# First stage turned round: token groups resident, key and value weights loaded by head, values stored transposed

**Profile.** One profiled execution on the slowest core, in us unless ns is written; L12 is line 12 of the kernel. 1 busy time (PEld: TensorE's weight loads), 2 busy tenths in 40 slices (PEclk: granted clock), 3 DMA queues, 4 the chain that ended last, 5 costly groups with the idle time before them and its releaser, 6 DMA issues.

```text
span 4899.7 us, 88288 instructions; the slowest of 8 cores (4865.3 to 4899.7 us)
## 1 busy us (share of the span) xinstructions
PE 4603.8 (94%) x33525; PEld 2628.4 (54%) x34112; DVE 1200.1 (24%) x2320; ACT 2603.9 (53%) x2481; POOL 166.6 (3%) x238
## 2 busy tenths in 40 slices
PE   1899989799999999999989999999999999999898
PEld 0444434345555555555556666666666666666543
DVE  2555443003333333333230000030000120000210
ACT  1222220003444444444588888888888888888400
POOL 0000000000000000000000000000000000000011
PEclk9999999899999999999999999999999999999999
DMA  9688887844665655556387787854343544444655
GB/s 211 178 209 202 205 200 140 219 109 111 122 130 127 129 123 128 131 118 132 92 216 156 142 184 153 198 159 114 110 132 104 162 132 109 124 113 112 174 141 132
DMA packets 475412, 721.16 MB, mean 147 GB/s; under 512 B 175931, under 2 KB 358203, under 8 KB 447163
## 3 DMA queue, kind: packets, MB, share of 16 engines
q1 hardware_dynamic: 423405, 593.16, 43.7%
q0 software_dynamic: 33696, 117.46, 16.7%
q10 hardware_dynamic: 17904, 4.86, 0.8%
HBM read 607.22 MB, written 164.77 MB: 158 GB/s over the span
## 4 chain that ended last, share of the span: by engine, by line
PE 82%; DMA 7%; SPq 4%; DVE 3%; issue 2%; ACT 1%; ACTq 0%; DVEq 0%; POOL 0%; POOLq 0%
PE pO L359 19%; PE pF L322 18%; PE st L344 17%; PE pF L420 17%; PE st L284 4%; PE st L309 4%; SPq L915 4%; DMA xh<-x_full 3%; PE st L297 2%; DMA x1c<-out 1%; DVE stat L618 1%; DMA v_d<-osv 1%; DMA bf_sb<-bff 1%; PE pF L427 1%; DMA ring<-xn 1%
## 5 line engine op out<-in xcount | busy, mean ns | idle before, releaser
L552 ACT ACTIVATE PT<-st,shift_b 128x1024 bf16<-128x1024 f32 x2048 | 2261.4, 1112 | 884.5 <-PE st L344 882.7
L359 PEld LDWEIGHTS pO<-vb,PT 128*128 128x128 bf16 x16384 | 1096.2, 98 | 511.5 <-issue 52.3
L359 PE MATMUL pO<-vb,PT 128*128 128x129 bf16 x16384 | 1267.7, 220 | 11.8 <-DVE xs L779 0.7
L344 PE MATMUL st<-qb,kb 128*128 128x512 bf16 x3760 | 1147.9, 380 | 38.1 <-ACT PT L552 13.8
L420 PE MATMUL pF<-Wf,xn2T 128*128 128x512 bf16 x3890 | 1087.3, 379 | 10.0 <-DVE fo L788 2.5
L322 PE MATMUL pF<-slot,Wq 128*128 128x512 bf16 x4096 | 1035.8, 379 | 0.0
L420 PEld LDWEIGHTS pF<-Wf,xn2T 128*128 128x128 bf16 x4096 | 392.1, 98 | 444.6 <-issue 9.5
L322 PEld LDWEIGHTS pF<-slot,Wq 128*128 128x128 bf16 x4096 | 380.1, 98 | 366.7
L788 DVE COPY fo<-pF 128x512 f32<-128x512 f32 x128 | 88.5, 691 | 1700.4 <-PE pF L427 1700.4
L284 PE MATMUL st<-ring,Wk 128*128 128x512 bf16 x2048 | 451.8, 382 | 26.4 <-ACT kraw L503 24.5
L344 PEld LDWEIGHTS st<-qb,kb 128*128 128x128 bf16 x4096 | 341.3, 98 | 189.7 <-issue 27.8
(11 more groups left out here) (61 smaller groups left out, 1446.4 us busy)
## 6 DMA issues: line engine op xcount, KB each, us to landing
Wf<-wfb_d SPq DMA_DIRECT2D x192, 512.0 KB, 6.7
xh<-x_full SPq DMA_DIRECT2D x60, 1024.0 KB, 9.9
vb<-v_d SPq DMA_DIRECT2D x32, 1040.0 KB, 10.3
xnT_d<-ring SPq DMA_DIRECT2D x16, 2048.0 KB, 14.8
Wq<-wq POOLq DMA_DIRECT2D x32, 1024.0 KB, 9.8
slot<-xnT_d SPq DMA_DIRECT2D x16, 2048.0 KB, 20.9
tab<-cs_q SPq DMA_DIRECT2D x128, 256.0 KB, 3.9
tab<-ss_q SPq DMA_DIRECT2D x128, 256.0 KB, 4.7
```

Source lines behind the costliest of these rows:

```text
L344: mm = t.matmul(st[p % 2][:, c * 512:(c + 1) * 512], keys[:, (2 * p + c) * 128:(2 * p + c + 1) * 128], qb[u % 2][:], start=True, stop=True)
L359: mm = t.matmul(pOt[b][:, 0:129], PT[G % NPT][:, c * 512 + b * 128:c * 512 + b * 128 + 128], vb[kk % 2][:, 2 * p + c, 0:129], start=(p == ...
L552: s.activation(PT[G % NPT][:], st[p % 2][:], AF.Exp, scale=1.0 / math.sqrt(128.0), bias=shift_b[:, 0:1]).then_inc(s_exp, 1)
```

**Old kernel.**

| | us |
|---|---|
| median of 3 runs | 4915.1 |
| the runs | 4908.19, 4915.1, 4974.09 |
| the profiled execution | 4901.27 |
| its span on the slowest core (core 6) | 4899.7 |
| spans of the eight cores | 4865.3 to 4899.7 |
| mean granted TensorE clock by core | 0.988 to 0.992 |
| TensorE matmul busy | 4603.8 (94% of the span) |
| ScalarE busy | 2603.9 (53%) |
| VectorE busy | 1200.1 (24%) |
| DMA traffic, mean over the span | 147 GB/s |

**Task.**

```python
# per layer: 32 query heads, 8 key/value heads, 128 channels each
h = layernorm(x)
q, k, v = h @ wq + bq, h @ wk + bk, h @ wv + bv      # 4096, 1024, 1024 columns
q, k = rope(q), rope(k)
p = softmax(q @ k.T / sqrt(128))                     # all keys, no mask
x = x + p @ v                                        # no output projection
h = layernorm(x)                                     # (8, 2048, 4096) for LoRA
y = h @ kernel + bias
y = y + (h @ A_eff.T) @ B_eff.T + (h @ A_sh.T) @ B_sh.T   # A_eff, B_eff: picked by gate
x = x + y
```

**Patch.** The loop is turned round. Four groups of 512 transposed tokens stand in four places (`XT`), and 2 MB blocks of f32 weights, one head of keys or of values each, are loaded in 44 loads; each load serves every group that stands there (2 to 4 of them, 1 at the end), and a group leaves after 16 loads. The core's own tokens come last and stay for the queries, so nothing is written to `xnT_d` or read back. All products have weights stationary and 512 tokens moving and rotate through four PSUM banks. The first 12 chunks are transposed by TensorE and the other 20 by DMA, in halves. ScalarE evicts values with the bias and stores them with channels as rows (`vT_d`); the second stage loads them with a transposing DMA. The rotation of the keys reads PSUM directly. The P tiles are five in place of six, and the value tiles have rows of 144 in place of 130.

In this diff the removed lines of functions that stand in full above are left out.

```diff
-NPT = 6
+NPT = 5
 NLORA = 146
 SG0 = 48
 FMM = 33
 VP = 130
-JP = 6
+VS = 144
+KP = 24
 NFG = 32
+JOIN = (0, 0, 7, 10, 19, 22, 26, 28)
+NLOAD = 44
+ITEMS = ([(l, 0) for l in range(4)] + [(l, 1) for l in range(4)]
+         + [(l, g) for l in range(4, NLOAD) for g in range(NG) if JOIN[g] <= l < JOIN[g] + 16])
+NI = len(ITEMS)
+STATS_AT = {5: 8, 8: 9, 10: 10, 12: 11, 14: 12, 17: 13, 19: 14, 22: 15, 41: 16, 44: 17, 47: 18, 49: 19,
+            51: 20, 54: 21, 56: 22, 59: 23, 61: 24, 64: 25, 66: 26, 69: 27, 71: 28, 74: 29, 76: 30, 79: 31}
+TURN_PE = {7: (16, 17), 9: (18,), 10: (19,), 12: (20, 21), 14: (22, 23)}
+TURN_DMA = {15: 12, 18: 13, 20: 14, 23: 15, 44: 16, 45: 17, 48: 18, 50: 19,
+            52: 20, 55: 21, 57: 22, 60: 23, 63: 24, 65: 25, 67: 26, 70: 27, 73: 28, 75: 29, 77: 30, 80: 31}
+TABK_AT = {8: 2, 18: 3, 46: 4, 52: 5, 66: 6, 74: 7}
+def is_key(n):
+    return ITEMS[n][0] % 2 == 0
+def head(n):
+    return (ITEMS[n][0] % 16) // 2
...
+def tokens(g):
+    return 512 * ((g + 4) % 8)
...
-    wv = nc.dram_tensor("wv", [2, 128, 16384], F32, kind="ExternalInput")
+    wv = nc.dram_tensor("wv", [KV, 128, 4096], F32, kind="ExternalInput")
...
-    xnT_d = nc.dram_tensor("xnT_d", [16, 128, 8192], BF16, kind="Internal")
     k_d = nc.dram_tensor("k_d", [KV, 128, S], BF16, kind="Internal")
-    v_d = nc.dram_tensor("v_d", [KV, 128, 32, VP], BF16, kind="Internal")
+    vT_d = nc.dram_tensor("vT_d", [KV, 128, S], BF16, kind="Internal")
...
-    Wk = [at(f"Wk{h}", [128, EC, 128], BF16, SB + 8 * K1 * h) for h in range(KV)]
-    Wv1 = at("Wv1", [128, EC, 512], BF16, SB + 64 * K1)
-    ring = at("ring", [128, 3, EC, 256], BF16, SB + 96 * K1)
-    xh = [at(f"xh{i}", [128, 2048], F32, RB + (16 + 8 * i) * K1) for i in range(3)]
+    XT = [at(f"XT{i}", [128, EC, 512], BF16, SB + 32 * K1 * i) for i in range(4)]
     xp = [at(f"xp{i}", [128, 2048], F32, SB + (64 + 8 * i) * K1) for i in range(4)]
-    xn = [at(f"xn{i}", [128, 4096], BF16, RB + (40 + 8 * i) * K1) for i in range(2)]
-    slot = [at(f"slot{i}", [128, 2, EC, 256], BF16, SB + 32 * K1 * i) for i in range(4)]
-    Wv2 = at("Wv2", [128, EC, 512], BF16, RB + 16 * K1 + 128)
+    Wx = [at(f"Wx{i}", [128, EC, 128], BF16, SB + (96 + 8 * i) * K1) for i in range(4)]
+    xh = [at(f"xh{i}", [128, 2048], F32, RB + (24 + 8 * i) * K1) for i in range(3)]
+    Wl = [at(f"Wl{i}", [128, EC, 128], BF16, RB + (24 + 8 * i) * K1) for i in range(3)]
...
-    vb = [at(f"vb{i}", [128, 32, VP], BF16, RB + 8 * K1 + 64 * VP * i) for i in range(2)]
-    P0 = RB + 8 * K1 + 128 * VP
+    vb = [at(f"vb{i}", [128, 32, VS], BF16, RB + 8 * K1 + 64 * VS * i) for i in range(2)]
+    P0 = RB + 8 * K1 + 128 * VS
     PT = [at(f"PT{i}", [128, 1024], BF16, P0 + 2 * K1 * i) for i in range(NPT)]
...
-    psK = [st[0][:, 0:512], st[0][:, 512:1024]]
-    psV = [st[1][:, 0:512], st[1][:, 512:1024]]
+    psA = [st[i // 2][:, 512 * (i % 2):512 * (i % 2) + 512] for i in range(4)]
...
+    def weights(l):
+        if l < 4:
+            return Wx[l], s_wx[l], 16
+        if l < 40:
+            return Wq[l % 2], s_ws[l % 2], 16 * ((l - 4) // 2 + 1)
+        if l < 43:
+            return Wl[l - 40], s_wl[l - 40], 16
+        return Wq[1], s_ws[1], 16 * 19
+    def turned_by_dma(eng, k):
+        eng.wait_ge(s_xt[k % 3], 16 * ((k - KP) // 3 + 1))
...
     def pe_stage_a(t):
...
+        for n in range(NI):
+            l, g = ITEMS[n]
+            W, landed, count = weights(l)
+            if n in (0, 4):
+                for k in range(2 * n, 2 * n + 8):
+                    for b in (0, 1):
+                        pe_transposes(t, k, b)
+            if n in (0, 1, 2, 3) or (l >= 4 and ITEMS[n - 1][0] != l):
+                t.wait_ge(landed, count)
+            if (l, g) == (JOIN[g], g) and g >= 1:
+                if 8 * g + 7 < KP:
+                    t.wait_ge(s_te, 16 * g + 16)
+                else:
+                    for k in range(8 * g + 5, 8 * g + 8):
+                        turned_by_dma(t, k)
+            if n >= 4 and is_key(n - 4):
+                t.wait_ge(s_kt, 4 * ordinal(n - 4) + 3)
+            elif n >= 4:
+                t.wait_ge(s_ve, ordinal(n - 4) + 1)
+            for e in range(EC):
+                if n == 0 and e % 8 == 0:
+                    t.wait_ge(s_te, 12 + e // 8 + 1)
+                mm = t.matmul(psA[n % 4], W[:, e, :], XT[g % 4][:, e, :], start=(e == 0), stop=(e == EC - 1))
+                if e == 16 and n in TURN_PE:
+                    for k in TURN_PE[n]:
+                        for b in (0, 1):
+                            pe_transposes(t, k, b)
+            mm.then_inc(s_it, 1)
...
-        if G == 1:
+        if G == 0:
+            t.wait_ge(s_kt, 4 * 64)
             t.wait_ge(s_ve, 64)
...
+    def act_value(s, n):
+        r = ordinal(n)
+        g = ITEMS[n][1]
+        s.wait_ge(s_it, n + 1)
+        if r >= 3:
+            value_stored(s, r - 3)
+        s.activation(osv[r % 3][:], psA[n % 4], AF.Identity, bias=bv_sb[:, head(n):head(n) + 1]).then_inc(s_ve, 1)
+        s.wait_ge(s_ve, r + 1)
+        s.dma_start(vT_d[head(n), :, tokens(g):tokens(g) + 512], osv[r % 3][:]).then_inc(s_ov[r % 3], 16)
...
+    def dve_krope(v, n):
+        r = ordinal(n)
+        h = head(n)
+        g = ITEMS[n][1]
+        ps, tb = psA[n % 4], tabK[g % 4]
+        v.wait_ge(s_it, n + 1)
+        v.wait_ge(s_tk[g % 4], 32 * (g // 4 + 1))
+        if r >= 1:
+            v.wait_ge(s_kt, 4 * r)
+        v.scalar_tensor_tensor(t1K[:], ps, bk_sb[:, h:h + 1], tb[:, 0, :], OP.add, OP.mult).then_inc(s_kt, 1)
+        v.scalar_tensor_tensor(t2K[0:64, :], ps[64:128, :], bk_sb[64:128, h:h + 1], tb[64:128, 1, :],
+                               OP.add, OP.mult).then_inc(s_kt, 1)
+        v.scalar_tensor_tensor(t2K[64:128, :], ps[0:64, :], bk_sb[0:64, h:h + 1], tb[0:64, 1, :],
+                               OP.add, OP.mult).then_inc(s_kt, 1)
+        v.wait_ge(s_kt, 4 * r + 3)
+        if r >= 3:
+            key_stored(v, r - 3)
+        v.tensor_add(ost[r % 3][:], t1K[:], t2K[:]).then_inc(s_kt, 1)
...
+        j, half = divmod(k, 2)
+        g, tc = divmod(j, 4)
+        row = tokens(g) + 128 * tc
+        eng.dma_start(buf[:], x_full[row:row + 128, half * 2048:half * 2048 + 2048]).then_inc(landed, 16)
+    def sp_kstore(y, n):
+        r = ordinal(n)
+        g = ITEMS[n][1]
+        y.wait_ge(s_kt, 4 * r + 4)
+        y.dma_start(k_d[head(n), :, tokens(g):tokens(g) + 512], ost[r % 3][:]).then_inc(s_os[r % 3], 16)
+    def sp_tabk(y, g):
+        if g >= 4:
+            y.wait_ge(s_kt, 4 * ordinal(last_key_of_group(g - 4)) + 4)
+        y.dma_start(tabK[g % 4][:, 0, :], cs_k[:, tokens(g):tokens(g) + 512]).then_inc(s_tk[g % 4], 16)
+        y.dma_start(tabK[g % 4][:, 1, :], ss_k[:, tokens(g):tokens(g) + 512]).then_inc(s_tk[g % 4], 16)
     def sp_turn(y, j):
...
+        g, tc = divmod(j, 4)
+        if tc == 0 and g == 3:
+            y.wait_ge(s_it, 8)
+        elif tc == 0:
+            y.wait_ge(s_it, last_of_group(g - 4) + 1)
+        for half in (0, 1):
+            k = 2 * j + half
+            y.wait_ge(s_app, k + 1)
+            y.dma_start_transpose(XT[g % 4][:, 16 * half:16 * half + 16, tc * 128:tc * 128 + 128],
+                                  xn[k % 3][:]).then_inc(s_xt[k % 3], 16)
...
+        for k in range(8, 19):
+            y.wait_ge(s_app, x_before(k) + 1)
+            xload(y, k)
+            if k == 10:
+                sp_kstore(y, 0)
+                sp_tabk(y, 1)
+            if k == 12:
+                sp_kstore(y, 2)
+        for n in range(5, NI + 1):
+            if n in TABK_AT:
+                sp_tabk(y, TABK_AT[n])
+            if is_key(n - 1):
+                sp_kstore(y, n - 1)
+            if n in TURN_DMA:
+                sp_turn(y, TURN_DMA[n])
+            if n == 116:
+                for k in (61, 62, 63):
+                    turned_by_dma(y, k)
+                r = ordinal(last_of_head(True, 0))
+                for m in (r - 2, r - 1, r):
+                    key_stored(y, m)
                 for i in range(4):
                     sp_k(y, 0, i)
+        r = ordinal(last_of_head(False, 0))
+        for m in (r - 2, r - 1, r):
+            value_stored(y, m)
+        sp_v(y, 0)
...
-        y.dma_start(vb[kk % 2][:], v_d[kk % KV]).then_inc(s_vl[kk % 2], 16)
+        y.dma_start_transpose(vb[kk % 2][:, :, 0:128], vT_d[kk % KV]).then_inc(s_vl[kk % 2], 16)
...
+    def pool_wload(g, l):
+        W, landed, _ = weights(l)
+        if l == 0:
+            g.wait_ge(s_x[4], 16)
+        elif l == 4:
+            g.wait_ge(s_x[6], 32)
+        elif l == 5:
+            g.wait_ge(s_ws[0], 16)
+        elif 6 <= l < 40:
+            g.wait_ge(s_it, last_of_load(l - 2) + 1)
+        elif l == 40:
+            g.wait_ge(s_app, 64)
+        elif l == 43:
+            g.wait_ge(s_it, last_of_load(39) + 1)
+        g.dma_start(W[:].rearrange("p e q -> p (e q)"),
+                    (wv if l % 2 else wk)[(l % 16) // 2]).then_inc(landed, 16)
```

(214 more changed lines are left out.)

242 lines of the change are left out of this document (32 added, 210 removed).

**Predicted.** TensorE was taken to bound the first stage once data is there, with 904 us of products kept and only idle time to win. Sum: 4915 - 24 (start) - 46 (middle) + 10 (attention) = 4855 us, range 4795 to 4925.

**Outcome.** The edit cost 4.1% of the run time.

| | before | after |
|---|---|---|
| runs, us | 4915.1, 4908.2 | 5100.5, 5122.8 |
| profiled execution, slowest core's span | 4899.7 | 5098.9 |
| spans of the eight cores | 4865.3 to 4899.7 | 4978.2 to 5098.9 |
| mean granted TensorE clock by core | 0.988 to 0.992 | 0.960 to 0.972 |
| first query product (end of the first stage) | 1116.4 | 1337.3 |

The ratio after to before is 1.0407, with a 95% interval of 1.0305 to 1.0509: the kernel became slower. The last two rows place it. The first stage ends 221 us later, and the rest is 22 us shorter; 221 - 22 is the 199 us between the spans. (The program has a slower state in which a whole die runs at a lower clock; such runs are left out, and where a profile was taken in one, only cores of the die at the normal clock are read.)

A forecast was written before the change was run, and what follows sets the result against it.

The forecast's parts named there:

- the charge of 25 us for stalls in the middle of the stage: First stage, middle: 25 us of stalls kept against the idle time saved, with 46 us still won there.
- Start of the stage: First stage, start: products begin near 65 us, 14 groups of 32 done at 210 us against under 11; 24 us won.
- The 7 us charged for turning six more chunks on TensorE: First stage, middle: six more token chunks turned by TensorE, not DMA, add some 7 us to its stream.
- The new order itself: First stage, middle: four PSUM banks and no respilled tokens take most of 78 us of later idle time; 46 us won net.
- Attention: Second stage: 32 value loads become DMA transposes and five P tiles replace six; 10 us charged.
- The strongest way to the other side: Second stage: slow transposes from DRAM hold SP's queue, delaying others 32 times by some 6 us; about 5037 us in all.

The follow-up runs named there:

- the run with both away: Changed kernel with token loads of the turned chunks back in SP's queue and weight loads 6 to 39 left out: 0.9753 of the kernel before, 4759 to 4769 us.
- the second profile of the changed kernel: Changed kernel run again without an edit, as a yardstick: one run of 5040.0 us, and a profiled one of 5118.8 us.

**Why the prediction was wrong.**

The prediction was 4855 us, a gain of about 1%, in a range of 4795 to 4925; the kernel took 5100 to 5123 us, 1.0407 of before.

**The main cause.** The change makes three kinds of DMA run side by side that the kernel before kept apart: DMAs that turn (transpose) token chunks (SP's queue), 36 weight loads in mid-stage (GpSimd's queue), and the token loads, now on ScalarE's queue. A turn beside other queues crawls: in three short stretches it moved 235 GB/s with nothing beside it, 24 GB/s beside token loads, 7 GB/s beside a weight load. Half chunks landed after 26.9 us as a median, where whole chunks had needed 14.2 us, and weight loads after 23 to 30 us (medians of keys and values). ScalarE stood 312.9 us at waits for turns, often with value products unevicted behind them, and weights came late, so TensorE's idle time in the first stage rose from 196 to 380 us and its granted clock between 200 and 900 us fell from 0.98 to 0.82. The first stage ended at 1337 us in place of 1116. Which wait ends the idle time varies: on the slowest core 186 us ended with a value eviction and 66 us with a weight load, on another core of the same execution 37 and 195 us. Two runs show that the collision is the cause and not the new order of work. With no work removed, and only waits added that keep weight loads and turns from being in flight together, turns landed after 5.3 us and weight loads after 9 to 10 us, the first stage ended at 1090 us and the kernel was level with the one before (0.9993, 0.9970 to 1.0016). Those waits also moved turns away from token loads, so this run shows the collision as a whole and not the weight loads' part of it. A kernel of the same new order, with the weight loads left out (work that it needs) and the token loads back in SP's queue, took 0.9753 of the time before, and its first stage ended at 982 us.

**The step that failed** is the charge of 25 us for stalls in the middle of the stage. The prediction took two durations from the old trace as constants, 11.8 us of SP's queue for a turn and 9.8 us for a weight load to land, and put 25 us of stalls beside them. Both had been measured where the two never met: in the old kernel GpSimd's queue waited 710 us for turns before it loaded weights again. The measured idle of the products was 320 us, not 25. It had noted that the weights come in again and again, but priced them by whether a load lands in time, not by what it does to the turns beside it.

**Start of the stage: right, the gain under-sized.** Products were to begin near 65 us and 14 groups of 32 to be done at 210 us, against fewer than 11. They began at 50.9 us (before: 132.7 us), and 508 matmuls, 15.9 groups, are recorded by 210 us against 332, 10.4 groups. That is 39 us at the 7.06 us of a group, where 24 us were forecast. The 7 us charged for turning six more chunks on TensorE were too few by the rows they were taken from: 192 of its transposes had been busy for 19.8 us before, and the 384 of the new kernel were busy for 38.0 us, 18 us more.

**The new order itself: right in direction.** Four PSUM banks and no spilled tokens were to take away most of the 78 us of later idle time. They can: with the weight loads left out and the tokens back in SP's queue the products waited 2.4 us in the whole stage, though the waits for weights are gone there too.

**Attention: no cost.** 10 us were charged for values turned while loaded and for five P tiles. The turning loads of values landed after 11.1 us as a median against 10.3 us for the plain ones, and the second stage was 22 us shorter than before. Why shorter was not tried.

**The strongest way to the other side** was given as slow turns from DRAM that hold SP's queue 32 times in the second stage, 5037 us. It lies nearer to the 5100 to 5123 us measured than the forecast does, but by luck: turns from DRAM landed nearly as soon as plain loads (11.1 against 10.3 us), and the whole loss is in the first stage, where no turn reads DRAM. That turns and loads would slow each other was among none of the ways named.

**How the queues share the DMA engines.** Of the Trainium skill, the page "DMA: Bandwidth & Descriptors", section "Issuing engines are not separate DMA queues", states that DMAs of ScalarE, SyncE and GpSimd run on the same 16 DMA engines and interleave; its section "Queues, rings and completion order" adds that each DMA engine goes round-robin between queues and drains one packet, by which the page means several descriptors, before it switches. By that rule a turn, which moves 256 B at a time, should lose much of its rate beside loads that move 8 KB at a time, and little of it in a queue shared with them in order. The trace agrees in direction: 24 and 7 GB/s beside other queues, and with the tokens back in its own queue the turns' median landing fell from 26.9 to 12.5 us. How unequal the shares are was not worked out from the rule. The page "Advanced Engine Details and Errata" of the Trainium skill, section "X-Bar Transpose (TRN2)", states that transposing DMAs are as fast as ordinary ones and expects 350 to 400 GB/s of them. The loads of values from DRAM agree with the first half, 11.1 against 10.3 us. The turns within SBUF don't: one reached 235 GB/s alone and a thirtieth of that beside a weight load; the measurement decides.

**What stays open.** The share of each queue can't be read off exactly: leaving weight loads out also removes TensorE's waits for them, and the waits that kept turns from weight loads kept them from token loads too. Why weight loads and evictions end such different parts of the idle time from core to core is open too. Whether it is the cast from f32, the software queue or only the packet size that makes weight loads the worse neighbour in the short stretches was not tried. By the median landing it is the other way round: 20.2 us with only token loads in another queue, 12.5 us with only weight loads.

**What to carry to other kernels.**

A DMA's duration in a trace holds for the neighbours that it had there: before a change lets weight or token loads run beside transposing DMAs, look up whether the old kernel kept them apart, and price a turn that meets another queue by a measurement in such company: here the median landing of a half chunk was 6.4 us with both neighbours away, 20.2 us beside token loads and 26.9 us beside both, and the longest took 77 us. Keep turns and the loads that would slow them in one queue in order, or make each wait for the other's landing; adding such waits brought this kernel from 1.0407 to 0.9993 of the time before. An engine that takes its work in order passes such a delay on: try not to put evictions that TensorE needs behind a wait for a transfer (no run here moved them).

**What the runs showed of the hardware.**

- DMA share and bytes can go apart: with turns, weight loads and token loads together the share was 1.03 at 118 GB/s, against 0.85 at 198 GB/s before. With the same transfers and waits that kept turns and weight loads apart, the share was 0.72 at 145 GB/s. A high share says that packets are in flight, not that bytes move.
- Medians hide a collision. In the kernel before with 24 weight loads added, the median landing of a turn went only from 14.2 to 16.1 us, and the longest to 86.9 us; the kernel lost about 250 us.
- In a 15 us stretch beside a weight load a packet of a turn took about 0.30 us, against 0.019 us with nothing beside it (estimates: the queue's share of 16 engines times the length of the stretch, by its packets, from 50.3% and 399 packets, and 112.1% of 4 us and 3706 packets).
- The granted clock followed TensorE's idle time: 1.00 to 0.99 where it was hardly idle (the run with both away, 0.992 to 0.994 over the span), 0.82 over 700 us where it was busy 452 us. The two levels are 2.4 and 1.2 GHz, so a stall costs more than its length: the 3680 products with the two tiles of the middle stage (`Wq`) were busy for 835.3 us in the second profile of the changed kernel, where TensorE was idle 400 us in the first stage, and for 795.4 us with both away, where it was idle 61 us.
